# Layer 0 experts computed on their 288 slots each, with rows moved through DRAM by indirect DMA

## The edit

A new stage takes the place of `experts_stage` in layer 0 alone. The gate now works out, for each token and each of its two choices, the slot (expert times 288 plus place) to which its row goes; a choice beyond the capacity is written to a spare row of its own and its share is set to zero. GpSimd issues 18 indirect DMAs (nine tiles, two choices, 128 rows of 768 bytes each) that scatter the normalised rows to a tensor in DRAM, whose slots were zeroed before. After all have landed, each expert's 288 rows are read back as three parts of 96 rows, transposed by TensorE, and both layers are computed on 288 slots. The outputs are stored to DRAM; after all eight experts, 18 indirect DMAs gather two rows for each token, and VectorE adds them times their shares. Weights are held for six experts.

```diff
--- before.py
+++ after.py
@@ -242,7 +242,7 @@
                 dst = st.sb("norm_z", [128, NT, FEAT])
         else:
             dst = src
-        self.z_ready, self.turned, self.spans = z_ready, turned, spans
+        self.z_ready, self.turned, self.spans, self.affine = z_ready, turned, spans, affine
 
         def load(sp):
 
@@ -757,6 +757,7 @@
     c["rpe_onehot"] = np.tile((b[:, None, :] == np.arange(nb)[None, :, None]), (GI, 1, 1))
     c["expert_number"] = np.tile(np.arange(8), (TT, 1))
     c["image_mask"] = np.kron(np.eye(GI), np.ones((TOK, 1)))
+    c["spare_slot"] = 2 * REAL_TOKENS + np.arange(2 * REAL_TOKENS).reshape(2, NT, TT).transpose(2, 0, 1)
     c["earlier"] = np.triu(np.ones((TT, TT)), 1)
 
     half = RQK // 2
@@ -802,12 +803,16 @@
         part = st.sb("part", [GT, BEST, GROUPS, LANES])
         before = st.sb("before", [GT, GROUPS, LANES])
         either = st.sb("either", [GT, GROUPS, LANES])
-        serves = st.sb("serves", [GT, GROUPS, LANES])
         earlier = st.sb("earlier", [GT, GT])
         every = st.sb("every", [GT, GT])
         loaded, made, filled, found, step, odds_ready, placed, before_ready = (
             st.sem(n) for n in ("loaded", "made", "filled", "found", "step", "odds_ready", "placed", "before_ready"))
-        n_loads = 3 + (capacity is not None) + (bias is not None)
+        n_loads = 3 + (capacity is not None) * 2 + (bias is not None)
+        if capacity is not None:
+            spare, position = st.sb("spare", [GT, BEST, GROUPS]), st.sb("position", [GT, BEST, GROUPS])
+            fits, slot = st.sb("fits", [GT, BEST, GROUPS]), st.sb("slot", [GT, BEST, GROUPS])
+            self.write_at, self.read_at = (st.sb(n, [GT, BEST, GROUPS], U32) for n in ("write_at", "read_at"))
+            self.share, self.routed = share, st.sem("routed")
 
         def load(sp):
 
...
@@ -876,6 +882,14 @@
             for b in range(BEST):
                 dve.tensor_tensor(pick[:, b], number[:, None, :].broadcast_to([GT, GROUPS, LANES]),
                                   chosen[:, :, b:b + 1].broadcast_to([GT, GROUPS, LANES]), ALU.is_equal).then_inc(step, 1)
+            if capacity is not None:
+                dve.wait_ge(step, 4)
+                dve.tensor_tensor(either[:], pick[:, 0], pick[:, 1], ALU.add).then_inc(filled, 1)
+                dve.wait_ge(filled, 5)
+                dve.sem_inc(before_ready, 1)
+                for g in range(1, GROUPS):
+                    dve.tensor_tensor(before[:, g, :], before[:, g - 1, :], either[:, g - 1, :], ALU.add).then_inc(before_ready, 1)
+                    dve.wait_ge(before_ready, g + 1)
             dve.wait_ge(odds_ready, 1)
             dve.tensor_scalar(whole[:], odds[:], 1.0, None, ALU.add).then_inc(step, 1)
             dve.wait_ge(step, 5)
@@ -883,26 +897,31 @@
             dve.wait_ge(step, 6)
             dve.tensor_tensor(share[:, :, 1], share[:, :, 0], odds[:], ALU.mult).then_inc(step, 1)
             dve.wait_ge(step, 7)
+            if capacity is not None:
+                places_of = place[0:GT, 0:GROUPS * LANES].rearrange("p (g e) -> p g e", e=LANES)
+                by_best = chosen[:].rearrange("p g b -> p b g")
+                dve.wait_ge(placed, 1)
+                dve.tensor_tensor(part[:], pick[:], places_of[:, None, :, :].broadcast_to([GT, BEST, GROUPS, LANES]), ALU.mult).then_inc(step, 1)
+                dve.wait_ge(step, 8)
+                dve.tensor_reduce(position[:], part[:], AX, ALU.add).then_inc(step, 1)
+                dve.wait_ge(step, 9)
+                dve.tensor_scalar(fits[:], position[:], float(capacity), None, ALU.is_lt).then_inc(step, 1)
+                dve.scalar_tensor_tensor(slot[:], by_best, float(capacity), position[:], ALU.mult, ALU.add).then_inc(step, 1)
+                dve.wait_ge(step, 11)
+                dve.tensor_tensor(position[:], slot[:], spare[:], ALU.subtract).then_inc(step, 1)
+                dve.tensor_scalar(self.read_at[:], slot[:], float(E * capacity - 1), None, ALU.min).then_inc(step, 1)
+                dve.wait_ge(step, 13)
+                dve.tensor_tensor(position[:], position[:], fits[:], ALU.mult).then_inc(step, 1)
+                dve.wait_ge(step, 14)
+                dve.tensor_tensor(self.write_at[:], position[:], spare[:], ALU.add).then_inc(self.routed, 1)
+                dve.tensor_tensor(share[:].rearrange("p g b -> p b g"), share[:].rearrange("p g b -> p b g"), fits[:], ALU.mult).then_inc(step, 1)
+                dve.wait_ge(step, 15)
+                return
             for b in range(BEST):
                 dve.tensor_tensor(part[:, b], pick[:, b], share[:, :, b:b + 1].broadcast_to([GT, GROUPS, LANES]), ALU.mult).then_inc(step, 1)
             dve.wait_ge(step, 9)
-            total = coef[0:GT, :, 0:LANES]
-            dve.tensor_tensor(total, part[:, 0], part[:, 1], ALU.add).then_inc(step, 1)
-            if capacity is not None:
-                dve.tensor_tensor(either[:], pick[:, 0], pick[:, 1], ALU.add).then_inc(step, 1)
-                dve.wait_ge(step, 11)
-                dve.sem_inc(before_ready, 1)
-                for g in range(1, GROUPS):
-                    dve.tensor_tensor(before[:, g, :], before[:, g - 1, :], either[:, g - 1, :], ALU.add).then_inc(before_ready, 1)
-                    dve.wait_ge(before_ready, g + 1)
-                dve.wait_ge(placed, 1)
-                dve.tensor_scalar(serves[:], place[0:GT, 0:GROUPS * LANES].rearrange("p (g e) -> p g e", e=LANES), float(capacity), None,
-                                  ALU.is_lt).then_inc(step, 1)
-                dve.wait_ge(step, 12)
-                dve.tensor_tensor(total, total, serves[:], ALU.mult).then_inc(step, 1)
-                dve.wait_ge(step, 13)
-            else:
-                dve.wait_ge(step, 10)
+            dve.tensor_tensor(coef[0:GT, :, 0:LANES], part[:, 0], part[:, 1], ALU.add).then_inc(step, 1)
+            dve.wait_ge(step, 10)
         self.choose = choose
 
 
@@ -1110,6 +1129,200 @@
+def routed_experts_stage(k, name, acc, w1, w2, func, gate, norm, plus):
+
+    E, HID = w1.shape[0], w1.shape[2]
+    FT = HID // 128
+    FH = FT // 2
+    F = 2 * THIRD
+    CAP = gate["capacity"]
+    PARTS = 3
+    ROWS = CAP // PARTS
+    HELD = 6
+    with Stage(k, name) as st:
+        rows = k.nc.dram_tensor(f"{st.name}_rows", (4 * REAL_TOKENS, FEAT), F32).ap()
+        outs = k.nc.dram_tensor(f"{st.name}_outs", (E * CAP, FEAT), F32).ap()
+        w1a, w1b = st.sb("w1a", [F, HELD, HID]), st.sb("w1b", [F, HELD, HID])
+        w2s = st.sb("w2s", [128, HELD, FT, FEAT])
+        z = st.sb("z", [128, NT, FEAT])
+        got = st.sb("got", [128, NT, 2, FEAT])
+        x_rows = st.sb("x_rows", [ROWS, E, PARTS, FEAT])
+        xa, xb = st.sb("xa", [F, 2, CAP]), st.sb("xb", [F, 2, CAP])
+        hid = st.sb("hid", [128, 2, FT, CAP])
+        sent = st.sb("sent", [ROWS, E, PARTS, FEAT])
+        hbank, obank = st.banks(FT), st.banks(2)
+        norm = Norm(k, st, hbank, thirds=True, dst=z, **norm)
+        chosen = Gate(k, st, None, gate["w"], None, CAP, *obank)
...
+        with st.block() as block:
+            @block.sync
+            def _(sp):
+                norm.load(sp)
+                chosen.load(sp)
+
+                def load(e):
+
+                    held = e % HELD
+                    if e >= HELD:
+                        sp.wait_ge(out_made, PARTS * (e - HELD + 1))
+                    for dst, src in ((w1a[:, held, :], w1[e, 0:F, :]), (w1b[:, held, :], w1[e, THIRD:FEAT, :]),
+                                     (w2s[:, held, :, :], w2[e].rearrange("(f p) n -> p f n", p=128))):
+                        sp.dma_start(dst, src).then_inc(weights_in[held], 16)
+                sp.wait_ge(blank, 1)
+                zero = got[:].rearrange("p g b d -> p (g b d)")
+                sp.dma_start(rows[0:E * CAP].rearrange("(p r) d -> p (r d)", p=128), zero).then_inc(zeroed, 16)
+                for e in range(HELD):
+                    load(e)
+                sp.wait_ge(scattered, 16 * 2 * NT)
+                for e in range(E):
+                    sp.dma_start(x_rows[:, e], rows[e * CAP:(e + 1) * CAP].rearrange("(j p) d -> p j d", p=ROWS)).then_inc(rows_in[e], 16)
+                for e in range(E):
+                    if e + HELD < E:
+                        load(e + HELD)
+                    sp.wait_ge(out_taken, PARTS * (e + 1))
+                    sp.dma_start(outs[e * CAP:(e + 1) * CAP].rearrange("(j p) d -> p j d", p=ROWS), sent[:, e]).then_inc(written, 16)
+
+            @block.gpsimd
+            def _(pool):
...
+                pool.wait_ge(zeroed, 16)
+                pool.wait_ge(chosen.routed, 1)
+                for g in range(NT):
+                    for b in range(2):
+                        pool.indirect_dma_start(rows, bass.IndirectOffsetOnAxis(ap=chosen.write_at[:, b, g:g + 1], axis=0), z[:, g, :], None).then_inc(scattered, 16)
+                pool.wait_ge(written, 16 * E)
+                for g in range(NT):
```

(148 more changed lines are left out.)

## The program it belongs to

```python
def moe(x_flat, w_g, c_fc, c_proj_e):
    n_tok, C = x_flat.shape                       # 1152, 192
    logits = x_flat @ w_g.T                       # 8 experts
    top_vals, top_idx = jax.lax.top_k(logits, 2)
    ...
    probs = jax.nn.softmax(masked, axis=-1)
    cap = get_capacity(n_tok)                     # 288
    flat_e = top_idx.reshape(-1)
    onehot = jax.nn.one_hot(flat_e, N_EXP, dtype=jnp.int32)
    pos = jnp.cumsum(onehot, axis=0) - onehot
    slot = jnp.take_along_axis(pos, flat_e[:, None], axis=1)[:, 0]
    valid = slot < cap
    ...
    dispatched = jnp.einsum('tec,td->ecd', sec, x_flat)
    h = jax.nn.gelu(jnp.einsum('ecd,edh->ech', dispatched, c_fc), approximate=False)
    out = jnp.einsum('ech,ehd->ecd', h, c_proj_e) # hidden width 768
    return jnp.einsum('tec,ecd->td', cb, out)
x = x + attention(layer_norm(x, ln1_w), c_attn_w, c_proj_w)
x_ln = layer_norm(x, ln2_w)
return x + moe(x_ln, w_g, c_fc, c_proj_e)
```

## The kernel as it stood

| | |
|---|---|
| time, median of 3 | 3016.18 us (3015.47 to 3020.36) |
| profiled execution: time, span | 3015.63 us, 3013.8 us |
| busy share of the span: TensorE, VectorE, ScalarE, GpSimd | 85%, 43%, 34%, 24% |
| mean granted clock of TensorE | 0.877 |
| layer 0's expert stage: first matmul of an expert, end of the last | 622.5 us, 921.5 us |

### Its profile

One profiled execution on the slowest core, in us unless ns is written; L12 is line 12 of the kernel. 1 busy time (PEld: TensorE's weight loads), 2 busy tenths in 40 slices (PEclk: granted clock), 3 DMA queues, 4 the chain that ended last, 5 costly groups with the idle time before them and its releaser, 6 DMA issues. The chain is left out here.

```text
span 3013.8 us, 42995 instructions
## 1 busy us (share of the span) xinstructions
PE 2568.3 (85%) x15843; PEld 1875.1 (62%) x15843; DVE 1305.7 (43%) x3263; ACT 1024.7 (34%) x2126; POOL 735.7 (24%) x940
## 2 busy tenths in 40 slices
PE   7999877899998888989589997445698899889886
PEld 5667656677776666756367774433475666567564
DVE  6985446620115522144421107966433443444343
ACT  2665422322222322212222222323443444354341
POOL 2344235410003511023300002211421440343140
PEclk9999785989998998999689998657599999899988
DMA  4320010111101111010011100002043344234323
GB/s 114 110 81 17 12 48 17 40 50 44 37 19 38 43 32 60 20 40 1 0 56 37 37 19 9 1 1 67 4 123 78 76 99 111 71 77 121 90 70 62
DMA packets 144463, 153.04 MB, mean 51 GB/s; under 512 B 19257, under 2 KB 131297, under 8 KB 144282
## 3 DMA queue, kind: packets, MB, share of 16 engines
q1 hardware_dynamic: 144282, 150.64, 18.7%
HBM read 106.98 MB, written 0.88 MB: 36 GB/s over the span
## 5 line engine op out<-in xcount | busy, mean ns | idle before, releaser
L1011 PEld LDWEIGHTS l_experts_bank<-l_experts_w2s,l_experts_hid 128*128 128x128 f32 x2160 | 349.4, 190 | 31.0 <-issue 20.2
L1011 PE MATMUL l_experts_bank<-l_experts_w2s,l_experts_hid 128*128 128x192 f32 x2160 | 366.3, 329 | 0.0
L1111 DVE SCALAR_TENSOR_TENSOR r<-l_experts_bank,coef,r 128x192 f32<-128x192 f32 x180 | 75.2, 418 | 638.7 <-PE l_experts_bank L1011 638.7
L1069 ACT ACTIVATE l_experts_hid<-l_experts_bank,l_experts_b1s 128x384 f32<-128x384 f32 x360 | 176.1, 588 | 443.0 <-PE l_experts_bank L1002 442.9
L1999 PE MATMUL l_soft_bank<-l_soft_XT,l_soft_w1a 64*128 64x512 f32 x576 | 271.3, 618 | 24.5 <-DVE l_soft_XT L2265 21.7
L1999 PE MATMUL l_soft_bank<-l_soft_XT,l_soft_w1b 64*128 64x512 f32 x576 | 270.4, 619 | 0.0
L996 PE MATMUL l_experts_bank<-hT,l_experts_w1a 64*128 64x384 f32 x720 | 261.5, 512 | 6.6 <-ACT l_experts_hid L1069 6.4
L2030 PEld LDWEIGHTS l_soft_bank<-l_soft_w2s,l_soft_hid 128*128 128x128 f32 x1536 | 248.1, 190 | 28.2 <-ACT l_soft_hid L2149 25.0
L2030 PE MATMUL l_soft_bank<-l_soft_w2s,l_soft_hid 128*128 128x192 f32 x1536 | 263.3, 329 | 0.0
L997 PE MATMUL l_experts_bank<-hT,l_experts_w1b 64*128 64x384 f32 x720 | 261.5, 512 | 0.0
L2149 ACT ACTIVATE l_soft_hid<-l_soft_bank,l_soft_b1s 128x512 f32<-128x512 f32 x192 | 116.2, 688 | 291.7 <-PE l_soft_bank L1999 291.7
(11 more groups left out here) (567 smaller groups left out, 5068.8 us busy)
## 6 DMA issues: line engine op xcount, KB each, us to landing
l_soft_Ys<-l_soft_ys SPq DMA_DIRECT2D x256, 96.0 KB, 3.5
l_soft_w2s<-L_ffn_w SPq DMA_DIRECT2D x64, 288.0 KB, 3.6
l_soft_w1a<-L_ffn_w SPq DMA_DIRECT2D x64, 192.0 KB, 2.4
l_soft_w1b<-L_ffn_w SPq DMA_DIRECT2D x64, 192.0 KB, 2.8
performer_P<-tok_x SPq DMA_DIRECT2D x16, 567.0 KB
performer_xt<-tok_xt SPq DMA_DIRECT2D x16, 506.5 KB
l_soft_b2s<-L_ffn_b SPq DMA_DIRECT2D x64, 96.0 KB, 3.5
l_attn_spread<-l_attn_values SPq DMA_DIRECT2D x90, 54.0 KB
```

The costliest lines, as they stand in the source:

```text
L1011: last = pe.matmul(oslot(g), hid[:, par, f, g * GT:(g + 1) * GT], w2s[:, par, f, :], start=(f == 0), stop=(f == FT - 1))
L1069: act.activation(hid[:, par, f, g0 * GT:(g0 + cnt) * GT], hbank[f][:, 0:cnt * GT], func, bias=bias).then_inc(hid_taken, 1)
L1111: dve.scalar_tensor_tensor(a, o, coef[0:GT, g, bass.ds(e, 1)], a, ALU.mult, ALU.add).then_inc(added, 1)
```

## Forecast, written ahead of the run

TensorE was taken as the bound. Routing 636 + scatter 27 + read-back 2.5 + experts 110 + store 2.5 + gather 27 + add 1 = 806 us stage end, was 921.5; 115 us saved, 2901 us, range 2865 to 2940.

## Measured

Change in run time: -4.2%.

The changed kernel takes 2893.11 us (median of 4; 2890.49 to 2897.99), the kernel before 3018.27 us beside it. The ratio is 0.9581 (95% interval 0.956 to 0.9602): some 125 us less. The profiled execution took 2891.81 us.

What follows compares the result with a forecast made beforehand.

Steps and rivals of the forecast that it cites:

- An expert at 13 us instead of 36: Expert computation on TensorE: cutting 1152 columns to 288 takes each expert from 36 to 13 us, 104 us for eight.
- The six transposes: Within each expert on TensorE: six transposes of rows add 1.2 us, estimated by their columns.
- the last GELUs: Between an expert's two layers: TensorE waits about 1 us as six evictions of some 0.5 us outlast the last pairs.
- The cold clock at 6 us: Start of the expert computation: 6 us added for TensorE's cold clock, as seen at the start of the stage before.
- Each indirect DMA at 1.4 us, pipelined, and 2 us for the last to land: Moves before and after the experts: 18 indirect scatters, later 18 indirect gathers, take 27 us each way.
- Routing done at 636 us: Start of the serial chain in the expert stage: routing must end before the scatters, at about 636 us.
- Reading back at 2.5 us and the last store at 2.5 us: Around the experts: reading the slots back takes 2.5 us, and storing the last expert's output 2.5 us.
- The strongest way to a slower kernel, 5 us for each indirect DMA in series: Scatters and gathers: 36 serialised transfers take 180 us instead of 54, kernel about 3027 us; chance of slower 0.04.

## Afterwards

### Why the prediction was right

Before the change, TensorE computed each of eight experts on all 1152 tokens, 299 us in all. The main cause of the gain is that it now computes each on 288 slots, 101.1 us in all; the rows' way through DRAM and the longer routing give 73 us of that back. The kernel got 125 us faster (ratio 0.958), where 115 us were forecast: 2893.11 us against 2901 us. The terms, each in turn:

- **An expert at 13 us instead of 36: right mechanism, 0.9 us too dear.** From expert to expert 12.1 to 12.2 us pass. The first layer takes 4.6 us and the second 6.1 us, as worked out. The second layer shrank to a third and not to a quarter: its slots are the stationary side in three parts of 96, so each expert has 18 matmuls of 192 columns where it had 54. The six transposes take 0.7 us instead of 1.2. TensorE then waits 0.8 us, where 1 us was forecast for the last GELUs; most of that wait (6.2 of 7.4 us over all experts) ends with ScalarE's copy of the next expert's transposed rows, which follows the GELUs on the same engine. With all eight experts computed twice, the stage grew by 98.1 us, which confirms the price.
- **The cold clock at 6 us: too dear.** At the first expert the granted clock is at its lower level, 0.50 of 2.4 GHz, after 30 us without a matmul and a routing stretch that ran at 0.51. The records of a pair come every 0.48 us until 668.4 us, then every 0.24 us. The first expert takes 14.1 us, 2.0 us more than the others; the first transposes and their eviction are another 2.1 us. Together with the term above, 110 us were forecast and 101.1 us measured.
- **Each indirect DMA at 1.4 us, pipelined, and 2 us for the last to land: near, in part by luck.** The 1.4 us was picked between the 0.6 us of a GpSimd instruction and the 1.8 us that a small load takes to land, and neither is the price of an issue. The scatters come every 1.27 us, the gathers every 1.25 us, and the last scatter lands 2.3 us after its issue starts: 24.1 us for the scatter, 24.8 us for the gather with the last add, where 27 and 28 were forecast. With half of them, and half of the bytes, the stage was 22.4 us shorter; with plain DMAs of as many rows of the same size it was 30.1 us shorter, so GpSimd's issue sets the time and not the bytes. The Trainium skill, page "DMA: Bandwidth & Descriptors", section "SWDGE vs HWDGE vs iDMA", has the descriptors of a GpSimd DMA computed by software on GpSimd; GpSimd's 0.96 us of busy time for each agrees with that. The fit in that page's section "Anatomy of one DMA — SWDGE (gpsimd) path" gives, as an estimate for 96 KB, 2.0 us plus 0.2 us; the trace has 2.3 us for a scatter and 2.6 us for a gather.
- **Routing done at 636 us, 28.5 us into the stage of before: this step missed, by 4.1 us.** It took 32.6 us. The forecast took the time at which VectorE reads the places in the kernel before, 635.9 us taken as 636. VectorE read the gate's scores 3.5 us later in the stage than there; 2.94 us of that is its clearing of the gather buffer ahead of the normalisation, which the sum had left out (moved to GpSimd, the stage was 2.6 us shorter), and the other 0.6 us was not isolated. From the places to the first scatter 2.6 us pass, which the sum had left out too: 1.7 us in which VectorE works out the slots and 0.9 us until GpSimd's first indirect DMA starts. Between scores and places the changed kernel is 1.9 us faster: the 36 matmul records that add up the earlier choices no longer stand behind a span of the first expert and start 3.3 us after the scores instead of 7.9, though they then take 7.8 us instead of 5.2, 0.21 us each at a granted clock of 0.50. The Trainium skill, page "TensorE: Matmul & The Clock Gate", section "Part 1: The HAM clock gate", says that the engine is throttled by default and that activity releases it; the trace agrees, with a granted clock of 0.51 through the routing, TensorE being busy 19.6 of its 32.6 us, that rises to full during the first expert.
- **Reading back at 2.5 us and the last store at 2.5 us: near,** 2.9 and 2.8 us.
- **The strongest way to a slower kernel, 5 us for each indirect DMA in series:** it did not happen. They are issued in series, one every 1.27 us, but with 2.3 us to land they overlap.

The errors are +4.1 us for the routing, -8.9 us for the experts, -2.9 and -3.2 us for the two moves, +0.7 us for the two small transfers. That is 10 us less than forecast for the stage, in part by terms that cancel. For the kernel it is 8 us: 2901 us was counted from a kernel before of 3016.18 us, and beside the changed kernel it took 3018.27 us.

### What to carry to other kernels

Skipping work that a router has made useless pays by the columns that TensorE no longer streams, less a chain in series: add up routing, moves and landings as idle time of the bound engine. Here 198 us of matmuls cost 73 us of chain. The largest part is the two moves, 48.9 us, paced by GpSimd's issue of one indirect DMA per 128 rows and not by the bytes: 30.1 us of the stage go when plain DMAs move as much. Whether an indirect DMA of more rows costs more to issue was not tried. Where the slots are the stationary side of a matmul, count passes of stationary tiles, not slots.

### What the runs showed of the hardware

An indirect DMA of 128 rows of 768 bytes takes 1.27 us of GpSimd's queue as a scatter and 1.25 us as a gather, while two plain DMAs wrote the same 1.8 MB in 6.2 us and fetched it in 7.3 us. TensorE is idle for 30 us around the scatter and for 33 us around the gather. Its granted clock was 0.50 already before the first of these; after the last expert it fell from 1.00 to 0.50 during the gather, and the next stage begins at 0.50. In the kernel before, where TensorE is idle for 5 us there, the next stage took 79.9 us, in the changed kernel 83.1 us, and 77.0 us in the run with the clearing on GpSimd, so a cost of that idle time to the next stage does not show above the variation.

The untouched stages vary more than the kernel's spread suggests. Everything ahead of the expert stage is the same code, 3812 matmul records, in all six traces, and it took 602.7 to 618.9 us, with a mean granted clock between 0.87 and 0.84 (first stretch: the changed kernel; second: the one with half of the indirect DMAs).

```profile
0.00:602.70 602.70, 511.49 (x3812) 378.36 (x3812) 389.96 (x1261) 259.40 (x463) 247.49 (x305) 0.87 0.20 55
```
```profile
0.00:618.90 618.90, 530.40 (x3812) 390.39 (x3812) 389.74 (x1261) 259.12 (x463) 246.26 (x306) 0.84 0.19 54
```

What follows the stage took 2083 to 2103 us. Differences of a few microseconds could be read only from the length of the stage itself; why the clock differs from one execution to the next was not tried.
